# A pipelined pair-GNN kernel: weighted sums spread over the slot, the tail moved later, the attention exponential taken as two factors

### What is the reference?

```python
hi = x @ W1[:H];  hj = x @ W1[H:]                 # x: (64, 128, 128)
h = relu(hi[:, :, None, :] + hj[:, None, :, :] + b1)
y = layernorm(h @ W2 + b2) * gamma + beta         # one row for every pair i, j
x1 = layernorm(x + einsum('bij,bijh->bih', adj, y))
Wh = x1 @ Ww.T + Wb
s = (Wh @ aw[:C])[:, :, None] + (Wh @ aw[C:])[:, None, :] + ab
e = exp(s) * adj
out = layernorm(x1 + (e / e.sum(axis=2, keepdims=True)) @ x1)
```

### What does the change do?

The eight weighted sums of an item stood behind units 4, 6, 7, 9, 10, 12, 13 and 15. Now they stand behind every odd unit: six behind units 5 to 15 of the same slot, and the last two behind units 1 and 3 of the next slot. The tail steps up to the first norm move four units later, GpSimd's pair weights and residual two units later, the attention product from unit 12 to 15, and the second norm with the store of the output into the slot after. The exponential of a sum of two terms becomes the product of two exponentials: `exp(sj)` scales the rows of `x1e` ahead of the attention product, which takes `adjS` itself as its stationary operand, and `exp(si)` scales the row sum and the inverse. This removes one product with the identity on TensorE, two 128x128 steps on ScalarE and one on VectorE, and adds one 128x2 and one 128x129 step on ScalarE and two 128x1 steps on VectorE.

```diff
@@ -56,8 +56,10 @@
 
     CHUNK = 4
     CHUNKS = GROUP // CHUNK
-    POOL_WEIGHTS_UNIT, POOL_RESIDUAL_UNIT = 5, 6
-    SUM_AT = {u: c for c, u in enumerate((4, 6, 7, 9, 10, 12, 13, 15))}
+    POOL_WEIGHTS_UNIT, POOL_RESIDUAL_UNIT = 7, 8
+    LATE = 2
+    SUM_AT = {u: c for c, u in enumerate(range(2 * LATE + 1, UNITS, 2))}
+    LATE_SUM_AT = {2 * n + 1: CHUNKS - LATE + n for n in range(LATE)}
 
     ctx = ExitStack()
     with ctx:
...
@@ -122,7 +124,8 @@
         tail_ps = ps("tail_ps", [S, 4, 128])
         att_ps = ps("att_ps", [S, 512])
         v = tail_ps[:, 2, :]
-        x1p = ex = att_ps[:, 2 * K:3 * K]
+        x1p = att_ps[:, 2 * K:3 * K]
+        z_e, z_r = att_ps[:, K + 1:K + 2], att_ps[:, K + 2:K + 3]
         x2p = att_ps[:, 3 * K:4 * K]
 
         s_w, s_w1 = sem("weights_loaded"), sem("first_layer_weights_loaded")
...
@@ -152,12 +155,12 @@
 
 
             for t in range(PEEL):
-                slot(t, t // 2, t % 2, True, True, t >= 1, t >= 2, min(t, 4))
+                slot(t, t // 2, t % 2, True, True, t >= 1, t >= 2, t >= 3, min(t, 4))
             with engine.Fori(0, (LOOP_END - PEEL) // BODY) as turn:
                 for s in range(PEEL, PEEL + BODY):
-                    slot(turn * BODY + s, turn * (BODY // 2) + s // 2, s % 2, True, True, True, True, 4)
-            for t in range(LOOP_END, B + 2):
-                slot(t, t // 2, t % 2, t < B, t + 1 < B, t <= B, True, 4)
+                    slot(turn * BODY + s, turn * (BODY // 2) + s // 2, s % 2, True, True, True, True, True, 4)
+            for t in range(LOOP_END, B + 3):
+                slot(t, t // 2, t % 2, t < B, t + 1 < B, t <= B, t <= B + 1, True, 4)
 
         def nth16(half, p, off):
 
...
@@ -190,10 +193,10 @@
                         sp.wait_ge(x_beta_ready, t - 2)
                     sp.dma_start(x_res[:, 1 - p, :], x[bass.ds(t - 1, 1)].rearrange("o s h -> (o s) h")).then_inc(xres_loaded[1 - p], 16)
                     sp.dma_start(adj_res[:, 1 - p, :], adj[bass.ds(t - 1, 1)].rearrange("o s h -> (o s) h")).then_inc(xres_loaded[1 - p], 16)
-                if tail:
-
-                    sp.wait_ge(out_ready, t - 1)
-                    sp.dma_start(out[bass.ds(t - 2, 1)].rearrange("o s h -> (o s) h"), x_out[:]).then_inc(stored[p], 16)
+                if finish:
+
+                    sp.wait_ge(out_ready, t - 2)
+                    sp.dma_start(out[bass.ds(t - 3, 1)].rearrange("o s h -> (o s) h"), x_out[:]).then_inc(stored[1 - p], 16)
 
             run_slots(sp, slot)
 
@@ -225,7 +228,7 @@
                     pool.wait_ge(s_zero, 1)
                 if early >= 3:
 
-                    pool.wait_ge(eT_ready, t - 2)
+                    pool.wait_ge(att_done, t - 2)
 
                 flat = wz[:]
                 columns = bass.AP(flat.tensor, flat.offset,
...
@@ -326,39 +329,43 @@
 
                             act.wait_ge(x_beta_ready, t - 2)
                         nc.scalar.activation(beta_part[:], beta_rows[:], ACT.Identity, scale=adj_sum[:, 0:1]).then_inc(beta_part_ready, 1)
-                    if tail and u == 3:
+                    if tail and u == 7:
                         act.wait_ge(oT_ps_s, t - 1)
                         if early >= 3:
 
                             act.wait_ge(f_ps_s, t - 2)
                         copy(oT_sb[:], tail_ps[:, 0, :]).then_inc(oT_sb_s, 1)
-                    if tail and u == 7:
+                    if tail and u == 11:
 
                         act.wait_ge(mv1_ready, t - 1)
                         nc.scalar.activation(ln1[:], mv1[:, 1:2], ACT.Ln, bias=epsc[:, 0:1]).then_inc(ln1_ready, 1)
                         act.wait_ge(ln1_ready, t - 1)
                         nc.scalar.activation(rs1[:], ln1[:], ACT.Exp, scale=-0.5).then_inc(rs1_ready, 1)
-                    if prep and u == 7:
+                    if prep and u == 8:
                         prep_copies(t + 1, early + 1)
                         copy(adjT[:, 1 - p, :], prep_ps[:, 1, :]).then_inc(adjT_sb_s, 1)
-                    if tail and u == 8:
+                    if tail and u == 13:
                         act.wait_ge(si_ready, t - 1)
-                        nc.scalar.activation(si_cols[:], ones[:], ACT.Identity, scale=si[:, 0:1]).then_inc(si_cols_ready, 1)
-                    if tail and u == 10:
-                        act.wait_ge(score_ps_s, t - 1)
-
                         act.wait_ge(sj_ready, t - 1)
-                        nc.scalar.activation(ex, tail_ps[:, 3, :], ACT.Exp, bias=sj[:, 0:1]).then_inc(ex_ready, 1)
-                    if tail and u == 14:
-
-                        act.wait_ge(mv2_ready, t - 1)
+                        if early >= 3:
+
+                            act.wait_ge(rz_ready, t - 2)
+                        nc.scalar.activation(e_ij[:], s_ij[:], ACT.Exp).then_inc(e_ready, 1)
+                        act.wait_ge(e_ready, t - 1)
+                        act.wait_ge(x1_ready, t - 1)
+                        nc.scalar.activation(x1s[:], x1e[:], ACT.Identity, scale=e_ij[:, 1:2]).then_inc(x1s_ready, 1)
+                    if finish and u == 2:
+
+                        act.wait_ge(mv2_ready, t - 2)
                         nc.scalar.activation(ln2[:], mv2[:, 1:2], ACT.Ln, bias=epsc[:, 0:1]).then_inc(ln2_ready, 1)
-                        act.wait_ge(ln2_ready, t - 1)
+                        act.wait_ge(ln2_ready, t - 2)
                         nc.scalar.activation(rs2[:], ln2[:], ACT.Exp, scale=-0.5).then_inc(rs2_ready, 1)
                     if pairs:
                         for k in range(u * QPU, (u + 1) * QPU):
 
                             if k == 0 and early >= 2:
+                                act.wait_ge(agg_done, (t - 1) * CHUNKS - LATE)
+                            if k == (CHUNKS - LATE) * QUARTS // CHUNKS and early >= 2:
                                 act.wait_ge(agg_done, (t - 1) * CHUNKS)
                             if k == 0 and early == 0:
 
...
@@ -438,72 +445,75 @@
                             dve.wait_ge(beta_part_ready, t - 2)
                         nc.vector.reduce_sum(adj_sum[:], adj_res[:, p, :], axis=mybir.AxisListType.X).then_inc(adj_sum_ready, 1)
 
-                    if tail and (u, e) == (0, 0):
+                    if tail and (u, e) == (4, 0):
 
                         dve.wait_ge(agg_done, (t - 1) * CHUNKS)
                         if early >= 3:
 
                             dve.wait_ge(oT_ps_s, t - 2)
                         nc.vector.tensor_scalar(o_sb[:], agg_ps[:, 0:K], part[:, 0:1], None, ALU.mult).then_inc(o_part, 1)
-                    if tail and u == 0 and 1 <= e < CHUNK:
+                    if tail and u == 4 and 1 <= e < CHUNK:
 
                         dve.wait_ge(o_part, (t - 2) * (CHUNK - 1) + e)
                         nc.vector.scalar_tensor_tensor(out=o_sb[:], in0=agg_ps[:, e * K:(e + 1) * K], scalar=part[:, e:e + 1],
                                                        in1=o_sb[:], op0=ALU.mult, op1=ALU.add).then_inc(
                                                            o_stored if e == CHUNK - 1 else o_part, 1)
 
-                    if tail and (u, e) == (5, 0):
+                    if tail and (u, e) == (9, 0):
                         dve.wait_ge(x_beta_ready, t - 1)
                         dve.wait_ge(f_ps_s, t - 1)
                         nc.vector.tensor_tensor(x1p, tail_ps[:, 1, :], x_beta[:], ALU.add).then_inc(x1p_ready, 1)
-                    if tail and (u, e) == (5, 1):
+                    if tail and (u, e) == (9, 1):
                         dve.wait_ge(x1p_ready, t - 1)
                         nc.vector.bn_stats(st1[:], x1p).then_inc(st1_ready, 1)
-                    if tail and (u, e) == (5, 2):
+                    if tail and (u, e) == (9, 2):
                         dve.wait_ge(st1_ready, t - 1)
 
                         dve.sem_inc(s_passed, 1)
                         nc.vector.bn_aggr(mv1[:], st1[:]).then_inc(mv1_ready, 1)
-                    if tail and (u, e) == (7, 0):
+                    if tail and (u, e) == (11, 0):
                         dve.wait_ge(rs1_ready, t - 1)
                         nc.vector.tensor_scalar(x1e[:, 0:K], x1p, mv1[:, 0:1], rs1[:, 0:1], ALU.subtract, ALU.mult).then_inc(x1_ready, 1)
 
-                    if tail and (u, e) == (7, 1):
+                    if tail and (u, e) == (11, 1):
                         nc.vector.tensor_tensor_reduce(out=s_terms[:, 1, :], in0=x1p, in1=v1row[:], scale=rs1[:, 0:1], scalar=0.0,
-                                                       op0=ALU.mult, op1=ALU.add, accum_out=si[:, 0:1]).then_inc(si_ready, 1)
-                    if tail and (u, e) == (7, 2):
+                                                       op0=ALU.mult, op1=ALU.add, accum_out=s_ij[:, 0:1]).then_inc(si_ready, 1)
+                    if tail and (u, e) == (11, 2):
                         nc.vector.tensor_tensor_reduce(out=s_terms[:, 0, :], in0=x1p, in1=v2row[:], scale=rs1[:, 0:1], scalar=score_c[:, 0:1],
```

(76 more changed lines are left out.)

### Where does the old version spend its time?

The page is one execution under the profiler, slowest core; times in us unless marked ns, Lnnn a source line. Parts: engine busy times, 40 slices in busy tenths (PEclk is TensorE's granted clock), DMA queues, the critical chain, the costliest instruction groups (busy, mean ns, idle before and its releaser), DMA issues.

```text
span 2454.9 us, 181527 instructions
## 1 busy us (share of the span) xinstructions
PE 2390.1 (97%) x73792; PEld 2063.3 (84%) x73792; DVE 2117.0 (86%) x17817; ACT 2231.9 (91%) x3841; POOL 2022.4 (82%) x1227
## 2 busy tenths in 40 slices
PE   8999999999999999999999999999999999999997
PEld 7888888878888888888888878888888888888885
DVE  7888888888888888888888888888888888888887
ACT  7999999989999899998999989999899998999996
POOL 7888888878888788888888878888788887888884
PEclk9999999999999999999999999999999999999999
DMA  0000000000000000000000000000000000000000
GB/s 20 11 13 15 11 15 16 10 17 12 14 16 10 17 16 10 16 13 14 15 10 15 15 12 15 10 15 16 11 16 11 14 15 11 15 16 10 15 11 8
DMA packets 48687, 33.45 MB, mean 14 GB/s; under 512 B 6208, under 2 KB 47808, under 8 KB 47808
## 3 DMA queue, kind: packets, MB, share of 16 engines
q1 hardware_dynamic: 46512, 21.12, 3.1%
q10 hardware_dynamic: 1296, 0.20, 0.0%
HBM read 17.11 MB, written 4.19 MB: 9 GB/s over the span
## 4 chain that ended last, share of the span: by engine, by line
PE 83%; ACT 9%; issue 4%; DVE 3%; POOL 0%; ACTq 0%; DMA 0%; DVEq 0%
PE y_ps L529 61%; PE agg_ps L574 18%; ACT h L288 5%; ACT y L270 3%; PE prep_ps L529 2%; DVE squares L515 2%; PE tail_ps L529 1%; ACT beta_part L328 1%; ACT ln_v L317 1%; PE att_ps L529 1%; DVE q L515 0%; POOL h L259 0%; ACT rstd L322 0%; DMA beta_rows<-in_L_gnn_beta_dram 0%; ACTq L367 0%
## 5 line engine op out<-in xcount | busy, mean ns | idle before, releaser
L259 POOL TENSOR_TENSOR h<-bT,aT 128x1024 f32<-128x1024 f32 x1024 | 1950.2, 1916 | 376.0 <-PE y_ps L529 354.8
L529 PEld LDWEIGHTS y_ps<-w_pair,h 128*32 128x32 f32 x65536 | 1837.8, 110 | 289.8 <-issue 208.2
L515 DVE CUSTOM_DVE_ANT_0 squares<-y_ps,y 128x128 bf16<-128x128 f32 x8192 | 1849.1, 286 | 265.9 <-ACT y L270 257.6
L529 PE MATMUL y_ps<-w_pair,h 128*32 128x128 f32 x65536 | 1973.3, 274 | 42.8 <-issue 25.3
L270 ACT ACTIVATE y<-y_ps 128x508 f32<-128x508 f32 x2048 | 1163.5, 596 | 164.7 <-PE y_ps L529 159.5
L288 ACT ACTIVATE h<-h 128x1024 f32<-128x1024 f32 x1024 | 1084.8, 1059 | 26.6 <-issue 14.9
L515 DVE DVE_READ_ACCUMULATOR2_ANT q<- 128x1 f32 x8192 | 679.6, 83 | 0.0
L574 PE MATMUL agg_ps<-y,wz 128*32 128x512 f32 x4096 | 548.7, 594 | 0.0
L574 PEld LDWEIGHTS agg_ps<-y,wz 128*32 128x32 f32 x4096 | 137.3, 110 | 3.8 <-issue 3.8
L451 DVE SCALAR_TENSOR_TENSOR o_sb<-agg_ps,part,o_sb 128x128 f32<-128x128 f32 x192 | 66.5, 346 | 0.2
L233 POOL TENSOR_TENSOR wz<-adjT,rstd 128x128 f32<-128x128 f32 x64 | 33.5, 523 | 34.2 <-ACT rstd L322 34.2
(11 more groups left out here) (90 smaller groups left out, 725.2 us busy)
## 6 DMA issues: line engine op xcount, KB each, us to landing
x_in<-in_x_dram SPq DMA_DIRECT2D x64, 64.0 KB, 2.3
adj_in<-in_adj_dram SPq DMA_DIRECT2D x64, 64.0 KB, 2.5
x_res<-in_x_dram SPq DMA_DIRECT2D x64, 64.0 KB, 2.0
adj_res<-in_adj_dram SPq DMA_DIRECT2D x64, 64.0 KB, 2.4
out_dram<-x_out SPq DMA_DIRECT2D x64, 64.0 KB, 1.6
w<-in_L_gnn_W_dram ACTq DMA_DIRECT2D x1, 64.0 KB, 2.3
w1a<-in_L_gnn_W_dram SPq DMA_DIRECT2D x1, 64.0 KB, 2.2
w1b<-in_L_gnn_W_dram SPq DMA_DIRECT2D x1, 64.0 KB, 2.2
```

What stands on the lines that cost most here:

```text
L259: nc.gpsimd.tensor_tensor(h[:, u % HRING].rearrange("k (r g) s -> k r g s", g=GROUPS), bT[:, p, :].unsqueeze(1).unsqueeze(1).broadcast_to( ...
L515: last = nc.vector.tensor_tensor_reduce(out=squares[:, k % YRING, n, :], in0=y_ps[k % YRING][:, n, :], in1=y[:, p, i, :], scale=1.0, scala ...
L529: last = nc.tensor.matmul(dst[cols], lhsT[:, cols], rhs, start=True, stop=True, tile_position=(0, g * GROUP))
```

### How fast was the old version?

| what | us |
|---|---|
| time, median of 3 runs | 2457.67 (2455.99 to 2457.86) |
| time of the profiled execution | 2456.72 |
| span of the profiled execution | 2454.9 |
| TensorE busy | 2390.1 (97%) |
| ScalarE busy | 2231.9 (91%) |
| VectorE busy | 2117.0 (86%) |
| GpSimd busy | 2022.4 (82%) |
| TensorE y_ps waiting for VectorE q | 10.2, 58 times |

### Did it help?

Slower: a run takes 0.53% more time than it did.

The changed kernel takes 2469.97 us, median of 5 runs (2467.45 to 2471.72), against 2456.84 us for the kernel before beside it: a ratio of 1.0053 with a 95% interval of 1.0039 to 1.0068. It is 13 us slower.

The account below looks back on a forecast made before the run. TensorE was taken to bound the kernel where the change acts. Nearly all of 0.75 us, plus 0.22 us for the score product, less 0.1 us, gave 0.87 us on some 62 slots, 54 us: 2405 us, range 2392 to 2435.

Parts of the forecast that it names:

- time is lost where units follow each other without a sum: Five units between an item's last sum and the next item's first: 9.71 us for 8.97 us of work, ScalarE busy 9.38.
- sums at every second unit give it back: A sum in every second unit gives ScalarE 4.35 us per two units; nearly all of 0.75 us a slot expected back.
- the 0.75 us of the prediction: TensorE's lost time in a slot: 37.32 us long, 36.6 us of work, some 0.75 us lost.
- score product: Small 128-column product on TensorE that the change removes; counted as 0.22 us a slot gained.
- The fear that GpSimd's pair weights would hold TensorE: Pair weights now wait for the late sum of unit 3; they or the `o_sb` chain might hold TensorE 1.2 us a slot.
- the wait for `o_sb`: Sum in unit 5 waits for `o_sb`, made in unit 4; put at 0.1 us a slot against the gain.
- the strongest way to the other side: `o_sb` chain or GpSimd's pair weights hold TensorE 1.2 us a slot; about 2478 us; chance of slower overall 0.08.
- The time of 2478 us: Forecast kernel time if the `o_sb` chain or GpSimd's pair weights hold TensorE for 1.2 us a slot.
- ScalarE's and VectorE's steps as traded, and off the path: ScalarE trades two steps for two, VectorE gains small steps; both off the path, no time counted for them.

### Why was the prediction wrong?

The prediction was 2405 us, faster; the kernel takes 2469.97 us, 0.53% slower than before (0.39% to 0.68%).

**The main cause of the outcome.** In each slot (16 units of 8 rows of pairs, with the weighted sums of the item before set among them) TensorE stands 1.22 us before the first weighted sum of an item, until VectorE has done the last of the four `o_sb` steps that empty `agg_ps`. With this sum one unit later and nothing else changed, the kernel took 2411.3 us, 59 us less. Before the change the steps stood in unit 0 and the first sum behind unit 4: in one slot of the trace the last step was over at 1492.03 us and the first sum came at 1497.48 us, 5.45 us later. The change made the sums of the old item end behind unit 3, the steps stand in unit 4, and the new item's first sum follows behind unit 5.

**What held.** That time is lost where units follow each other without a sum, and that sums at every second unit give it back: right. The loss was 0.64 us in the median slot; the 0.75 us of the prediction came from one slot that was 0.1 us longer than most. The waits of matmuls into `y_ps` for `q` fell from 58 to 2 in the changed kernel itself. With the four steps one behind the other and the second norm moved to the middle of the slot, a slot lasted 36.34 us, which is TensorE's bare work with the score product (0.22 us) gone, and the kernel took 2388.2 us. The fear that GpSimd's pair weights would hold TensorE did not come true: they were done 3.89 us before the first sum.

**The step that failed: the size of the wait for `o_sb`.** The prediction named this place, put 0.1 us a slot on it, and gave 1.2 us a slot as the strongest way to the other side. It was 1.22 us. The time of 2478 us named for that way counts the 1.2 us on top of the 0.1; 1.22 us in place of the 0.1 in the prediction's own sum gives 2457.7 + 62 x (1.22 - 0.75 - 0.22), some 2473 us. The median slot went from 37.22 to 37.57 us, 0.35 us more; the parts are -0.64 (stretch without sums) - 0.22 (score product) + 1.23 (wait, in the median slot) = +0.37 us. Of the 63 stretches from the first sum of an item to that of the next, the six in which the loop turns got 5.8 us shorter together and the other 57 got 15.5 us longer; with 1.1 us at the start and the end this is the 10.7 us between the two spans (the medians of the times are 13.1 us apart).

The prediction gave no working for its 0.1 us. Steps that began as soon as the last sum was over and took four times 0.35 us would have been done 1.4 us after the start of unit 4, and TensorE needs 3.49 us for units 4 and 5. Two things made the real chain so much longer:

- VectorE begins it 2.17 us after TensorE has started unit 4, since in its program the chain stands behind the squares of unit 3 (its row statistics), and those wait for ScalarE's copies.
- With squares between its four steps, the chain takes 2.39 us. With the steps one behind the other they took 1.50 us, and the kernel 2412.8 us, with one wait of 0.4 us for the squares pushed back.

Both could be read in the trace of the kernel before, where TensorE starts unit 0 at 1487.77 us:

```profile
1489.64 0.34 DVE L447 TENSOR_SCALAR o_sb<-agg_ps,part 128x128 f32<-128x128 f32 x1
...
1491.68 0.35 DVE L451 SCALAR_TENSOR_TENSOR o_sb<-agg_ps,part,o_sb 128x128 f32<-128x128 f32 x1
```

There the chain began 1.87 us after its unit had started and took 2.39 us. An estimate from these rows, as if the chain fared in unit 4 as in unit 0 and the first sum came 3.49 us after its start, is 1.87 + 2.39 - 3.49 = 0.77 us of wait, not 0.1.

**A step that was left out: the second norm.** The prediction counted ScalarE's and VectorE's steps as traded, and off the path. But the second norm came from units 12 to 14 into units 0 to 2, where ScalarE also has `ln_v`, `rstd` and `beta_part` to do; in the slot read in the trace of the changed kernel it then has no recorded wait for 12 us, from unit 0 to past the first sum. Moved to units 6 to 9 alone, the kernel took 2442.1 us: the chain began 0.41 us sooner, and 28 us came back. With the sums at their old places the same steps cost as much, but as waits for `q`: 2466.8 us with the second norm in units 0 to 2 and 2445.5 us with it in the middle, the five units without sums taking 10.02 and 9.61 us. So at the old places the move of the second norm cost 21 us, and with it the kernel was 11 us slower than before the change although a product was gone.

**The wait in three parts.** Start of the chain after unit 4's start, length of the chain, and 0.15 us to the matmul, less the 3.49 us that TensorE needs for units 4 and 5. The first three rows add up by their nature; what they show is that one edit changes the start alone and the other the length alone. The last row is the test, as both together should leave no wait:

| kernel | start | length | wait worked out | wait measured | time |
|---|---|---|---|---|---|
| changed | 2.17 | 2.39 | 1.22 | 1.22 | 2470.0 |
| second norm moved | 1.76 | 2.39 | 0.81 | 0.81 | 2442.1 |
| steps together | 2.19 | 1.50 | 0.35 | 0.35 | 2412.8 |
| both | 1.76 | 1.50 | none (-0.08) | none | 2388.2 |

Could ScalarE and VectorE have had too much to do for the whole stretch, with this wait only the place where it showed? With the steps only put one behind the other, and so with the same work in the stretch, 57 us were gained and next to nothing of it turned into waits for `q`. With the first sum alone put off by a unit, 0.25 us a slot turned into lost time in unit 6. That much of this reading holds, and no more.

The Trainium skill, page "Perfetto Trace Analysis", section "Optimization Strategy", says that a gap repeated on the engine that should be saturated can mean a lack of memory for the next tile. The gap here, seen 63 times, fits that in one way: `agg_ps` is a single buffer that must be emptied before the next item's sums. No run gave it a second buffer. But with the memory as it was, the order of a few small VectorE and ScalarE steps was enough to close the gap.

### What carries over to other kernels?

When sums into one accumulator are spread more evenly, look at the hand-over between two rounds. Compare the time from the last sum to the first of the next round with two things: when the emptying engine really arrives there in its own program, and how long its chain is with everything interleaved. Both can be read in the trace before the change. An engine's average slack says nothing about it; here VectorE was busy for 86% of the span and still came 1.22 us late each slot. Small steps moved to a slot's start are not free if the engines run without a pause there; the same steps in the middle of the slot cost nothing that could be seen, as the slot was down to TensorE's 36.34 us.

### What did the runs show of the hardware?

On VectorE, an independent step started sooner behind a 128x128 step than a dependent one did. Behind the first `o_sb` step, 0.35 us long, squares that do not need its result started 0.27 us after its start (1501.44 to 1501.71 us in the changed kernel). With the steps one behind the other, the next `o_sb` step, which waits for it by semaphore, started 0.38 us after (1503.42 to 1503.80 us). Even so the four steps in a row were over 0.89 us sooner than with two squares between each two of them (1.50 against 2.39 us).
